# Half chunks of target nodes in a graph layer: one selecting product per edge tile, from a table that holds high and low parts together

## The chip, the cores and the metric

The kernel runs on one core of a Trainium2 chip. The metric is the device time of one execution in microseconds. Before the change the median of three runs is 1239.42 us (1234.01 to 1242.45). The profile comes from one further execution, which took 1238.19 us; its span, from the first recorded instruction to the last, is 1236.3 us.

## The reference, cut to what matters

There are 1250 nodes with 1024 features each, and 40000 edges that are sorted by their target node. The layer adds three things to `x`: an attention over the edges (the graph part), a linear attention over all nodes (the mix part), and then a quantised feed-forward part. The change touches the graph part alone:

```python
x = x @ W_down                              # 1250 x 256
xl = (x @ Wl).reshape(n, H, D); xr = (x @ Wr).reshape(n, H, D)
msg = xl[src] + xr[dst]                     # one row of 256 per edge
act = jnp.where(msg > 0, msg, NEG_SLOPE * msg)
e = jnp.einsum('ehd,hd->eh', act, att)      # four scores per edge
m = jax.ops.segment_max(e, dst, num_segments=n)
p = jnp.exp(e - m[dst])
denom = jax.ops.segment_sum(p, dst, num_segments=n)
alpha = p / (denom[dst] + 1e-16)
out = jax.ops.segment_sum(alpha[..., None] * xl[src], dst, num_segments=n)
```

Each node's edge to itself, which the reference appends to the list, is handled apart. The kernel fetches `xl[src]` by gathering rows, and forms `xr[dst]` by multiplying a table of `xr` with a matrix that has a one where an edge's target is.

## The kernel before, in words

The kernel has five stages, one after the other, with all engines meeting between them: prepare (`prepare`, L196, 0 to 108 us of the span), score (L836, 108 to 661), maxima (L1202, to 705), aggregate (L1490, to 972) and finish (L1866, to the end).

Edges are cut into 313 tiles of 128, nodes into 10 chunks of 125. Since edges are sorted by target, a tile belongs to one chunk, or to two where a chunk's border lies in it. The unit of work is a pair of a tile and a chunk: 313 + 9 = 322 pairs, filled up to 324, worked off as 81 groups of 4. In prepare VectorE finds the pairs: nine counts of the targets below a chunk's border (L781), a product on TensorE that sums them over partitions (`chunk_counts`), and a row of tiny operations (L788 to L800) that give every pair its tile and its chunk. Prepare also normalises `x` (ScalarE, L579) after VectorE's moments, and runs TensorE through ten chunks with `transposes` (L496), `down` (L513 to L515), `xd_transposes` and `left_right` (L540), each a fixed number of chunks behind the one before. ScalarE copies each chunk's `xr` (L611) and its high part (L613, float32r), and GpSimd subtracts to get the low part (L463).

In score, all engines work through the groups in a fixed written order. For a group, GpSimd issues four gathers of 128 rows (L983) into one of five buffers; before it reuses a buffer it waits for VectorE's add of five groups earlier, and for SP's store of the gathered rows. ScalarE makes the selecting matrix (L1076, L1078) from a broadcast row of local target numbers that SP loads. TensorE's `target_rows` (L1006) selects the target rows: for each pair one product with the high part of the chunk's 125 rows and one with the low part, eight of 256 columns per group, into one of two PSUM buffers; it waits for VectorE's add of two groups earlier. VectorE adds the gathered rows (L1155), takes a copy, multiplies (L1162) and reduces (L1163). Between its `target_rows`, TensorE works off 576 units of three products each for the mix part (L1023 to L1025, `panel_units`), spread evenly over the groups, with transposes and small products between them.

In aggregate the same 81 groups are read back (SP) and summed with one-hot matrices made by VectorE (L1761) in TensorE products (L1646, L1648), beside dense work for the mix and feed-forward parts. The maxima and finish stages don't go by groups.

Of the kernel before, what the change touches and what calls it, by code (L numbers as in the profile page):

```python
# [5 lines left out]
ALU = mybir.AluOpType  # L6
# [6 lines left out]
ds = bass.ds  # L13
# [15 lines left out]
NPAIR = -(-(NT + NC - 1) // GP) * GP  # L29
# [18 lines left out]

assert NC * C == N and NJ * PERJ + 1 == NG and NPAIR <= PB * P

# [37 lines left out]
def allocate(nc, ctx):  # L88
# [13 lines left out]
    k.chunk_list = nc.dram_tensor("chunk_list", (PB, P), I32, kind="Internal").ap()  # L102
# [30 lines left out]
    width = max(NC * 2 * HID, NPAIR * EXTW)  # L133
# [5 lines left out]
    k.xr_parts = parts[0:C, 0:NC * 2 * HID].bitcast(F32R).rearrange("p (c s w) -> p c s w", c=NC, s=2)  # L139
# [18 lines left out]
def allocate_late(nc, ctx, k):  # L158

    k.s_load = [ctx.enter_context(nc.semaphore(f"s_load{i}")) for i in range(AGG_SLOTS)]  # L160
    k.agg_gath = ctx.enter_context(nc.sbuf_tensor("agg_gath", [P, AGG_SLOTS, GP, XW], F32))
    k.prob = ctx.enter_context(nc.sbuf_tensor("prob", [P, PB * P, HEADS], F32))
    k.node_iota = ctx.enter_context(nc.sbuf_tensor("node_iota", [P, C], F32))
    k.zeros = ctx.enter_context(nc.sbuf_tensor("zeros", [1, 512], BF16))
# [14 lines left out]
def local_load(sp, k, b):  # L179
# [3 lines left out]
    for part in ROWS_SPLIT:  # L183
        sp.dma_start(k.local_bc[part, b % 2, 0:groups, :].rearrange("p g t -> p (g t)"),
                     flat[:, LB * b * GP * TE:(LB * b + groups) * GP * TE].to_broadcast([part.stop - part.start, groups * GP * TE])
                     ).then_inc(k.s_loc[b % 2], 16)
# [9 lines left out]
def prepare(nc, a, k):  # L196
# [5 lines left out]
    with ExitStack() as ctx:  # L202
# [13 lines left out]
        k.local_bc = nc.alloc_sbuf_tensor_at("local_bc", [C, 2, LB, GP * TE], BF16, offset=rows_at + 8 * KC * P)  # L216
# [21 lines left out]
        zsum = S("zsum", [C, HID])  # L238
# [20 lines left out]
        counts = S("counts", [C, NC - 1])  # L259
        bounds = S("bounds", [P, 2, NC - 1])  # L260
        pair_iota = S("pair_iota", [P, PB])
        chunk_of = S("chunk_of", [P, PB])
        chunk_125 = S("chunk_125", [P, PB])
        cmp9 = S("cmp9", [P, NC - 1])
        nine = S("nine", [P, NC - 1])
        tile_of = S("tile_of", [P, PB])
        tile_i = S("tile_i", [P, PB], I32)
        chunk_i = S("chunk_i", [P, PB], I32)
# [6 lines left out]
        valid = S("valid", [P, PB, TE])  # L275
# [9 lines left out]
        ps_down = ps_d, ps_c  # L285
# [58 lines left out]
        s_lst = sem("s_lst", ctx)  # L344
        s_crow = sem("s_crow", ctx)
# [5 lines left out]
        with nc.Block() as block:  # L351
            @block.sync
            def _(sp):
# [37 lines left out]
                sp.dma_start(chunk_row[:, :], chunk_list.rearrange("(a b) p -> a (b p)", a=1)).then_inc(s_crow, 16)  # L391
# [17 lines left out]
            def _(pool):  # L409
# [11 lines left out]
                nc.gpsimd.iota(part_iota[:, :], pattern=[[1, 1]], base=0, channel_multiplier=-1,  # L421
                               allow_small_or_imprecise_dtypes=True).then_inc(s_const, 1)
                nc.gpsimd.iota(nine[:, :], pattern=[[1, NC - 1]], base=1, channel_multiplier=0,
# [37 lines left out]
                for c in range(NC):  # L461
                    pool.wait_ge(s_hi, c + 1)
                    nc.gpsimd.tensor_tensor(xr_parts[:, c, 1, :], xr[:, c % 2, :], xr_parts[:, c, 0, :].bitcast(F32),  # L463
# [3 lines left out]
            def _(pe):  # L467
# [13 lines left out]
                pe.wait_ge(s_const, 6)  # L481
# [5 lines left out]
                def chunk_counts():  # L487
                    pe.wait_ge(s_cnt, 1)
                    pe.matmul(ps_c[:, 0:NC - 1], ones[0:C, :], counts[:, :], start=True, stop=True).then_inc(s_cntp, 1)
# [10 lines left out]
                def down(c):  # L500
# [5 lines left out]
                    if c == 1:  # L506
                        pe.wait_ge(s_tile, 1)
                    if c >= 2:
                        pe.wait_ge(s_xd, c - 1)
# [34 lines left out]
                for i in range(NC + 4):  # L544
                    for lag, stage in ((0, transposes), (2, down), (3, xd_transposes), (4, left_right)):
# [14 lines left out]
            def _(act):  # L560
# [44 lines left out]
                def copy_lr(c):  # L605
# [7 lines left out]
                    act.activation(xr_parts[:, c, 0, :], xr[:, c % 2, :], ACT.Copy).then_inc(s_hi, 1)  # L613
# [15 lines left out]
                for i in range(2, NC + 4):  # L629
# [10 lines left out]
                    for lag, stage in ((0, copy_xt), (2, copy_xd), (3, copy_xdt), (4, copy_lr)):  # L640
# [4 lines left out]
            def _(v):  # L645
# [93 lines left out]
                def tables(c):  # L739
# [3 lines left out]
                    q.do(v.tensor_tensor(zsum[:, :], xl_keep[:, c, 0:HID], xr[:, c % 2, :], ALU.add))  # L743
                    v.sem_inc(s_rowx, 1)
                    q.do(v.scalar_tensor_tensor(out=zsum[:, :], in0=zsum[:, :], scalar=-1.0, in1=zsum[:, :], op0=ALU.mult, op1=ALU.max))
                    q.do(v.tensor_tensor(zsum[:, :], zsum[:, :], att_b[0:C, :], ALU.mult))
                    q.do(v.tensor_reduce(zred[:, :], zsum[:, :].rearrange("p (a b) -> p a b", b=DH), AX.X, ALU.add))
                    q.do(v.tensor_tensor(self_score[:, c, :], zred[:, :], xl_keep[:, c, HID:XW], ALU.add))

                def pair_lists():  # L750
# [4 lines left out]
                    for b in range(PB):  # L755
                        q.mark(v.tensor_scalar(local_t[:, b, :], rows_df[:, b, :], chunk_125[:, b:b + 1], None, ALU.subtract))
                    q.wait()
                    q.do(v.tensor_copy(local_b[:, :, :], local_t[:, :, :]))
                    v.sem_inc(s_local, 2)
                    q.do(v.tensor_scalar(valid[:, :, :], local_t[:, :, :], 0.0, None, ALU.is_ge))  # L760
                    q.do(v.scalar_tensor_tensor(out=valid[:, :, :], in0=local_t[:, :, :], scalar=float(C), in1=valid[:, :, :],
                                                op0=ALU.is_lt, op1=ALU.mult))
# [1390 lines left out]
```

## Time and profile before

| | |
|---|---|
| median of 3 runs | 1239.42 us (1234.01 to 1242.45) |
| profiled execution | 1238.19 us, span 1236.3 us |
| granted TensorE clock, mean | 0.926 |
| busy share of the span | TensorE products 83%, weight loads 66%, VectorE 73%, ScalarE 50%, GpSimd 32% |
| instructions | TensorE 5061 products, VectorE 1572, ScalarE 1378, GpSimd 399 |
| bytes | 220.79 MB moved, mean 179 GB/s |

The busy shares are means over five stages with different limits, so each stage is read by itself. Products on TensorE are pipelined and their ends are modelled: from the start of one to the start of the next less time passes than one's stated duration.

### The profile page before, as it was taken

The page shows a single profiled execution, that of the slowest core. Times are in us where ns is not written, and L with a number is a line of the kernel's source. Part 1 is how long each engine was busy: PE and PEld are TensorE (multiplying, and loading weights), DVE is VectorE, ACT ScalarE, POOL GpSimd, SP SyncE. Part 2 cuts the span into 40 slices and gives each one's busy share as a digit, 9 for nine tenths or more (in the row PEclk, how much of TensorE's full clock was granted, in tenths as well). Part 3 has the DMA queues.
Part 4 walks back from the last instruction along what each step waited for, and adds up shares of the span by engine and source line. Part 5 has one row for each costly group of instructions (what it writes and reads, how often), then busy time and mean ns, then how long its engine had stood idle before and what let it go on. Part 6 is the DMA issues. An engine that isn't in the chain of part 4 may idle for free. (4 is left out here: it accounts for less than half of the span.)

```text
span 1236.3 us, 16735 instructions
## 1 busy us (share of the span) xinstructions
PE 1027.5 (83%) x5061; PEld 816.7 (66%) x5061; DVE 907.9 (73%) x1572; ACT 614.0 (50%) x1378; POOL 396.1 (32%) x399
## 2 busy tenths in 40 slices
PE   2797399898999989889896569999999698999933
PEld 1686288888898978889894257777778244444412
DVE  6864267667686866677778669999996478887892
ACT  4354255556455655465563347777777223432421
POOL 0214666666666766666630000000000200000000
PEclk9898699899998999899897879999999799999966
DMA  9173677677777777777742486677887253332222
GB/s 240 22 242 107 207 215 247 209 233 226 223 230 228 233 229 244 223 224 232 226 143 76 183 243 193 240 223 239 246 230 231 58 146 87 91 92 67 47 36 33
DMA packets 107995, 220.79 MB, mean 179 GB/s; under 512 B 24331, under 2 KB 56676, under 8 KB 107800
## 3 DMA queue, kind: packets, MB, share of 16 engines
q1 hardware_dynamic: 86391, 153.91, 37.8%
q0 software_dynamic: 20064, 56.35, 20.3%
q10 hardware_dynamic: 1456, 9.46, 2.2%
q8 instruction: 47, 0.77, 0.3%
q14 instruction: 37, 0.30, 0.1%
HBM read 157.22 MB, written 73.01 MB: 186 GB/s over the span
## 5 line engine op out<-in xcount | busy, mean ns | idle before, releaser
L983 POOL DMA_INDIRECT score_gath<-xl_rows,misc x324 | 345.7, 1067 | 183.3 <-issue 96.4
L1023 PE MATMUL score_ps_m<-x_hi,score_w_hi 128*128 128x416 f32 (+1 forms) x576 | 215.2, 374 | 21.4 <-issue 15.0
L1155 DVE TENSOR_TENSOR score_zb<-score_gath,score_ps_x 128x1024 f32<-128x1024 f32 x81 | 98.8, 1219 | 170.7 <-remote 139.9
L1025 PE MATMUL score_ps_m<-x_hi,score_w_lo 128*128 128x416 f32 (+1 forms) x576 | 209.6, 364 | 13.5 <-issue 13.5
L1024 PE MATMUL score_ps_m<-x_lo,score_w_hi 128*128 128x416 f32 (+1 forms) x576 | 209.8, 364 | 11.7 <-issue 11.7
L1646 PE MATMUL agg_ps_o<-agg_gath,agg_hot 128*125 128x256 f32 x648 | 187.2, 425 | 21.6 <-DVE agg_hot L1761 21.1
L1705 ACT ACTIVATE agg_gath<-agg_gath,prob 128x64 f32<-128x64 f32 x648 | 158.2, 338 | 19.5 <-DMA agg_gath<-edge_rows 19.2
L1646 PEld LDWEIGHTS agg_ps_o<-agg_gath,agg_hot 128*125 128x125 f32 x648 | 101.0, 193 | 55.9 <-issue 48.0
L1023 PEld LDWEIGHTS score_ps_m<-x_hi,score_w_hi 128*128 128x128 f32 x576 | 112.8, 196 | 30.5 <-issue 28.8
L1025 PEld LDWEIGHTS score_ps_m<-x_hi,score_w_lo 128*128 128x128 f32 x576 | 112.9, 196 | 19.8 <-issue 18.0
L1024 PEld LDWEIGHTS score_ps_m<-x_lo,score_w_hi 128*128 128x128 f32 x576 | 113.4, 197 | 17.0 <-issue 15.7
L1648 PE MATMUL agg_ps_o<-ext,agg_hot 128*125 128x18 f32 x324 | 119.1, 368 | 0.0
L1083 ACT ACTIVATE score_zb<-score_zb 128x1024 f32<-128x1024 f32 x81 | 85.8, 1059 | 62.0 <-DVE score_zb L1155 49.6
L1006 PE MATMUL score_ps_x<-parts,score_mask_t 125*128 x648 | 98.3, 291 | 17.2 <-issue 11.0
L1976 PE MATMUL fin_ps_y<-mix_w,phi_c 128*125 128x512 f32 x240 | 106.1, 593 | 2.8 <-DVEq L2085 2.8
L1006 PEld LDWEIGHTS score_ps_x<-parts,score_mask_t 125*128 125x128 f32 x648 | 93.0, 197 | 21.9 <-issue 21.0
L1163 DVE TENSOR_REDUCE score_e<-score_zb 128x16 f32<-128x1024 f32 x81 | 98.8, 1220 | 2.8
L1162 DVE TENSOR_TENSOR score_zb<-score_zb,misc 128x1024 f32<-128x1024 f32 x81 | 98.9, 1220 | 0.2
L1976 PEld LDWEIGHTS fin_ps_y<-mix_w,phi_c 128*125 128x125 f32 x240 | 44.8, 187 | 58.9 <-issue 53.6
L1960 POOL DMA_DIRECT2D out<-fin_y x10 | 8.4, 841 | 212.5 <-ACT fin_y L2052 189.2
L58 POOL DMA_DIRECT2D xb_rows<-in_L_mix_bo x10 | 8.9, 890 | 190.7 <-ACT agg_piece L1712 119.4
L1648 PEld LDWEIGHTS agg_ps_o<-ext,agg_hot 128*125 128x125 f32 x324 | 62.3, 192 | 9.9
(323 smaller groups left out, 1690.3 us busy)
## 6 DMA issues: line engine op xcount, KB each, us to landing
edge_rows<-score_gath SPq DMA_DIRECT2D x81, 520.0 KB
agg_gath<-edge_rows SPq DMA_DIRECT2D x81, 520.0 KB, 4.4
local_bc<-local_rows SPq DMA_DIRECT2D x40, 224.0 KB
score_gath<-xl_rows,misc POOLq DMA_INDIRECT x324
xb_rows<-in_x ACTq DMA_DIRECT2D x1, 5000.0 KB, 17.7
phi_c<-phi_rows SPq DMA_DIRECT2D x10, 500.0 KB, 3.8
xb_rows<-in_L_mix_bo POOLq DMA_DIRECT2D x10, 500.0 KB, 7.1
x_bo<-xb_rows SPq DMA_DIRECT2D x10, 500.0 KB
```

Of the source, the lines that this page charges most:

```text
L983: nc.gpsimd.indirect_dma_start(out=gath[:, g % GS, q, :], out_offset=None, in_=xl_rows, in_offset=bass.IndirectOffsetOnAxis(ap=src_idx[:, ...
L1006: m = pe.matmul(ps_x[:, u, q // 2, (q % 2) * HID:(q % 2 + 1) * HID], mask_t[:, u, q * TE:(q + 1) * TE], xr_flat[:, ds(cs[q] * (2 * HID) + ...
L1023: pe.matmul(acc, w_hi[:, i % 2, kk, :], x_hi[:, kk, cols], start=(kk == 0), stop=False)
L1024: pe.matmul(acc, w_hi[:, i % 2, kk, :], x_lo[:, kk, cols], start=False, stop=False)
L1025: mm = pe.matmul(acc, w_lo[:, i % 2, kk, :], x_hi[:, kk, cols], start=False, stop=(kk == KC - 1))
L1155: v.tensor_tensor(zb[:, u, :].rearrange("p (q d) -> p q d", q=GP), gath[:, g % GS, :, 0:HID], ps_x[:, u, :, :].rearrange("p h (q d) -> p ( ...
L1162: own.do(v.tensor_tensor(z, z, att_b[:, :].unsqueeze(1).to_broadcast([P, GP, HID]), ALU.mult))
L1163: own.do(v.tensor_reduce(e16[:, :], zb[:, g % 2, :].rearrange("p (a d) -> p a d", d=DH), AX.X, ALU.add))
L1646: pe.matmul(o_flat[0:C, ds(cs[q] * HID, HID)], lhs.bitcast(F32), gath[:, g % GS, q, 0:HID], start=False, stop=False, skip_group_check=True)
L1648: m = pe.matmul(o_flat[0:C, ds(cs[q] * EXTW + EXTRA, EXTW)], lhs, ext_flat[:, (g * GP + q) * EXTW:(g * GP + q + 1) * EXTW], start=False, s ...
L1705: t = act.activation(part, part, ACT.Copy, scale=k.prob[:, g * GP + q, h:h + 1])
L1976: pe.matmul(ps_y[0:C, half, :], phi_c[:, c % 2, kk, :], mix_w[:, kk, cols], start=(kk == EARLY[c]), stop=False)
```

## The change

Each chunk of 125 nodes is divided into a half of 64 and one of 61. The unit of work is now a pair of a tile and a half chunk: 313 + 19 = 332 pairs, 83 groups. The table of target rows has 20 half chunks; each holds its high parts in partitions 0 to 63 and its low parts in partitions 64 to 127. The selecting matrix has its one twice, in partition p and in 64 + p, so that one product per pair adds high and low. The mask is 128 partitions high, as is the broadcast that SP loads (one transfer where there were two).

To fill that table, each chunk's high and low parts are first written side by side (`xr_both`), four products with shifting matrices on TensorE (`half_rows`) move them to their partitions, and ScalarE copies the result (`copy_halves`). VectorE counts 19 borders in place of 9 and works out chunk, half, first node, size and place of each pair. The aggregate stage still sums by whole chunks and gets a second list of chunk numbers (`chunk_late`). Cut to its core:

```diff
+NS, HALF = 2 * NC, 64
+START = [C * (i // 2) + HALF * (i % 2) for i in range(NS)]
+NPAIR = -(-(NT + NS - 1) // GP) * GP
...
+                def half_rows(c):
+                    pe.wait_ge(s_parts, c + 1)
+                    if c:
+                        pe.wait_ge(s_tcp, c)
+                    else:
+                        pe.wait_ge(s_tile, 1)
+                    for h in range(2):
+                        for i in range(2):
+                            at = HALF * (1 - i)
+                            t = pe.matmul(ps_c[:, h * HID:(h + 1) * HID], k.shift[0:C, h, at:at + P], k.xr_both[:, i, :],
+                                          start=(i == 0), stop=(i == 1))
+                    t.then_inc(s_tm, 1)
...
-                for i in range(NC + 4):
-                    for lag, stage in ((0, transposes), (2, down), (3, xd_transposes), (4, left_right)):
+                for i in range(NC + 5):
+                    for lag, stage in ((0, transposes), (2, down), (3, xd_transposes), (5, half_rows), (4, left_right)):
...
+                    if c:
+                        act.wait_ge(s_tm, c)
+                    act.activation(k.xr_both[:, 0, :], xr[:, c % 2, :], ACT.Copy).then_inc(s_hi, 1)
+
+                def copy_halves(c):
+                    act.wait_ge(s_tm, c + 1)
+                    act.activation(xr_parts[:, 2 * c:2 * c + 2, :].rearrange("p s w -> p (s w)"), ps_c[:, 0:2 * HID], ACT.Copy
+                                   ).then_inc(s_tcp, 1)
...
-                for c in range(NC - 1):
-                    q.do(v.tensor_scalar(scratch[:, :], o.dst_f[:, :], float(C * (c + 1)), None, ALU.is_lt, ALU.add,
-                                         accum_out=counts[:, c:c + 1]))
-                v.sem_inc(s_cnt, 1)
+                def count(first, end):
+                    for i in range(first, end):
+                        q.do(v.tensor_scalar(scratch[:, :], o.dst_f[:, :], float(START[i + 1]), None, ALU.is_lt, ALU.add,
+                                             accum_out=counts[:, i:i + 1]))
+
+                count(0, NC)
                 low_part(2)
                 rms_scale(1)
+                count(NC, NS - 1)
+                v.sem_inc(s_cnt, 1)
                 v.wait_ge(s_cntp, 1)
...
-                        for part in range(2):
-                            m = pe.matmul(ps_x[:, u, q // 2, (q % 2) * HID:(q % 2 + 1) * HID],
-                                          mask_t[:, u, q * TE:(q + 1) * TE],
-                                          xr_flat[:, ds(cs[q] * (2 * HID) + part * HID, HID)],
-                                          start=(part == 0), stop=(part == 1))
+                        m = pe.matmul(ps_x[:, u, q // 2, (q % 2) * HID:(q % 2 + 1) * HID],
+                                      mask_t[:, u, q * TE:(q + 1) * TE], xr_flat[:, ds(cs[q] * HID, HID)], start=True, stop=True)
                     m.then_inc(s_xr, 1)
```

Beside this, both of `down`'s results go to one PSUM buffer, so `down` of a chunk waits for ScalarE's copy of the chunk before; and GpSimd makes the shifting matrices at the start with eight small operations.

## Rows read from the trace of the kernel before

**Rows 1.** Busy time by stretch: length, five engines (with counts), clock, DMA share, GB/s.
```profile
110.00:150.00 40.00, 20.39 (x85) 17.25 (x86) 7.68 (x11) 9.92 (x14) 25.93 (x27) 0.67 0.67 204
150.00:600.00 450.00, 412.66 (x2335) 391.30 (x2334) 322.49 (x432) 251.64 (x387) 295.82 (x275) 0.96 0.75 228
705.00:960.00 255.00, 230.69 (x1158) 181.53 (x1156) 220.46 (x356) 176.91 (x701) 13.86 (x16) 0.96 0.75 225
```

**Rows 2.** The page's costliest groups: busy, mean ns of one, idle before, releaser.
```profile
L983 POOL DMA_INDIRECT score_gath<-xl_rows,misc x324 | 345.7, 1067 | 183.3 <-issue 96.4
...
L1006 PE MATMUL score_ps_x<-parts,score_mask_t 125*128 x648 | 98.3, 291 | 17.2 <-issue 11.0
```

**Rows 3.** Waits of the whole span: total us, times, longest.
```profile
DVE score_zb L1155 <- remote: 139.9, 26, 21.5
...
POOL score_gath L983 <- DVE score_zb L1155: 83.1, 22, 6.6
...
DVE score_zb L1155 <- PE score_ps_x L1006: 22.6, 12, 6.0
```

**Rows 4.** The tile of TensorE's selected rows: min/median/max ns, first and last start.
```profile
L1155 DVE TENSOR_TENSOR score_zb<-score_gath,score_ps_x x81: 1209/1221/1223, 116.0 to 655.0; 128x1024 f32<-128x1024 f32 x81
```

**Rows 5.** Timeline of VectorE, 390 to 414 us: start, duration, line, idle before.
```profile
393.43 1.22 DVE L1155 TENSOR_TENSOR score_zb<-score_gath,score_ps_x 128x1024 f32<-128x1024 f32 x1 [2.80 <-remote]
...
397.93 1.22 DVE L1155 TENSOR_TENSOR score_zb<-score_gath,score_ps_x 128x1024 f32<-128x1024 f32 x1
...
402.42 1.22 DVE L1155 TENSOR_TENSOR score_zb<-score_gath,score_ps_x 128x1024 f32<-128x1024 f32 x1
...
407.87 0.68 DVE L1180 TENSOR_REDUCE w_max<-w_peak 128x1 f32<-128x512 f32 x1
413.03 1.22 DVE L1155 TENSOR_TENSOR score_zb<-score_gath,score_ps_x 128x1024 f32<-128x1024 f32 x1 [4.49 <-remote]
```

**Rows 6.** Timeline of GpSimd in the same stretch.
```profile
395.48 1.71 POOL L983 DMA_INDIRECT score_gath<-xl_rows,misc  x1 [3.37 <-DVE score_zb L1155]
...
411.58 0.94 POOL L983 DMA_INDIRECT score_gath<-xl_rows,misc  x1 [0.30 <-issue]
```

**Rows 7.** Timeline of TensorE in the same stretch.
```profile
399.82 1.11 PE L1006 MATMUL score_ps_x<-parts,score_mask_t 125*128 x8
...
407.58 1.12 PE L1006 MATMUL score_ps_x<-parts,score_mask_t 125*128 x8
408.53 0.35 PE L1023 MATMUL score_ps_m<-x_hi,score_w_hi 128*128 128x416 f32 x1
```

**Rows 8.** Timeline of VectorE, 31.5 to 56 us.
```profile
32.02 0.49 DVE L781 TENSOR_SCALAR_CACHE_REDUCE scratch<-dst_f 125x320 f32<-125x320 f32 x1 [0.19 <-DVE rn L671]
...
36.25 0.49 DVE L781 TENSOR_SCALAR_CACHE_REDUCE scratch<-dst_f 125x320 f32<-125x320 f32 x1
...
39.26 0.17 DVE L788 TENSOR_SCALAR bounds<-ps_c 128x9 f32<-128x9 f32 x1 [0.22 <-DVE rn L671]
39.47 0.17 DVE L789 TENSOR_SCALAR bounds<-bounds 128x9 f32<-128x9 f32 x1
```

**Rows 9.** Timeline of TensorE, 53 to 83 us.
```profile
55.90 1.93 PE L496 MATMUL ps_t<-ident,x_rows 125*128 125x125 f32 x8 [3.56 <-ACT x_rows L579]
...
63.48 1.02 PE L496 MATMUL ps_t<-ident,x_rows 125*128 125x125 f32 x8
...
69.55 1.02 PE L496 MATMUL ps_t<-ident,x_rows 125*128 125x125 f32 x8
```

**Rows 10.** Timeline of TensorE, then GpSimd, at prepare's end.
```profile
99.15 1.95 PE L540 MATMUL ps_lr<-wlr,xd_t 128*125 128x512 f32 x4 [0.29 <-ACT xr L611]
...
101.95 1.96 PE L540 MATMUL ps_lr<-wlr,xd_t 128*125 128x512 f32 x4
...
102.33 0.73 POOL L463 TENSOR_TENSOR parts<-xr,parts 125x256 fp32r<-125x256 f32 x1 [2.06 <-ACT parts L613]
```

**Rows 11.** Timeline of TensorE, the last groups of aggregate, four L1648 rows each.
```profile
955.70 0.36 PE L1648 MATMUL agg_ps_o<-ext,agg_hot 128*125 128x18 f32 x1
...
957.87 0.36 PE L1648 MATMUL agg_ps_o<-ext,agg_hot 128*125 128x18 f32 x1
```

More of the change, by code:

```diff
@@ L47 @@
 EARLY = [KC, 3, 3, 3, 3] + [0] * (NC - 5)
-assert NC * C == N and NJ * PERJ + 1 == NG and NPAIR <= PB * P
+assert NC * C == N and NJ == 8 and NPAIR <= PB * P
 class Tensors:
@@ L182, in local_load @@
     flat = k.local_rows.rearrange("(a r) t -> a (r t)", a=1)
[L183 to L186, printed above, removed]
+    sp.dma_start(k.local_bc[:, b % 2, 0:groups, :].rearrange("p g t -> p (g t)"),
+                 flat[:, LB * b * GP * TE:(LB * b + groups) * GP * TE].to_broadcast([P, groups * GP * TE])
+                 ).then_inc(k.s_loc[b % 2], 16)
 def weight_load(sp, a, k, i):
@@ L258, in prepare @@
         scratch = S("scratch", [C, EC])
-        counts = S("counts", [C, NC - 1])
-        bounds = S("bounds", [P, 2, NC - 1])
+        counts = S("counts", [C, NS - 1])
+        bounds = S("bounds", [P, 2, NS - 1])
         pair_iota = S("pair_iota", [P, PB])
         chunk_of = S("chunk_of", [P, PB])
-        chunk_125 = S("chunk_125", [P, PB])
-        cmp9 = S("cmp9", [P, NC - 1])
-        nine = S("nine", [P, NC - 1])
+        first_of = S("first_of", [P, PB])
+        chunk_c = S("chunk_c", [P, PB])
+        odd = S("odd", [P, PB])
+        place = S("place", [P, PB])
+        size_of = S("size_of", [P, PB])
+        cmp9 = S("cmp9", [P, NS - 1])
+        nine = S("nine", [P, NS - 1])
+        iota_64 = S("iota_64", [P, 1])
         tile_of = S("tile_of", [P, PB])
         tile_i = S("tile_i", [P, PB], I32)
-        chunk_i = S("chunk_i", [P, PB], I32)
+        chunk_i = S("chunk_i", [P, 2 * PB], I32)
         rows_d = S("rows_d", [P, PB, TE], I32)
@@ L488, in chunk_counts @@
                     pe.wait_ge(s_cnt, 1)
-                    pe.matmul(ps_c[:, 0:NC - 1], ones[0:C, :], counts[:, :], start=True, stop=True).then_inc(s_cntp, 1)
+                    pe.matmul(ps_c[:, 0:NS - 1], ones[0:C, :], counts[:, :], start=True, stop=True).then_inc(s_cntp, 1)
                 def transposes(c):
@@ L628, in _ @@
                 normalise(4)
-                for i in range(2, NC + 4):
+                for i in range(2, NC + 5):
                     if i == 4:
@@ L639, in _ @@
                         act.dma_start(flat(k.xb_rows), flat(a["x"])).then_inc(k.s_xb, 16)
-                    for lag, stage in ((0, copy_xt), (2, copy_xd), (3, copy_xdt), (4, copy_lr)):
+                    for lag, stage in ((0, copy_xt), (2, copy_xd), (3, copy_xdt), (4, copy_lr), (5, copy_halves)):
                         if 0 <= i - lag < NC + (stage is copy_xdt):
@@ L755, in pair_lists @@
                     for b in range(PB):
-                        q.mark(v.tensor_scalar(local_t[:, b, :], rows_df[:, b, :], chunk_125[:, b:b + 1], None, ALU.subtract))
+                        q.mark(v.tensor_scalar(local_t[:, b, :], rows_df[:, b, :], first_of[:, b:b + 1], None, ALU.subtract))
                     q.wait()
                     q.do(v.tensor_copy(local_b[:, :, :], local_t[:, :, :]))
-                    v.sem_inc(s_local, 2)
+                    v.sem_inc(s_local, 1)
                     q.do(v.tensor_scalar(valid[:, :, :], local_t[:, :, :], 0.0, None, ALU.is_ge))
-                    q.do(v.scalar_tensor_tensor(out=valid[:, :, :], in0=local_t[:, :, :], scalar=float(C), in1=valid[:, :, :],
-                                                op0=ALU.is_lt, op1=ALU.mult))
+                    for b in range(PB):
+                        q.mark(v.scalar_tensor_tensor(out=valid[:, b, :], in0=local_t[:, b, :], scalar=size_of[:, b:b + 1],
+                                                      in1=valid[:, b, :], op0=ALU.is_lt, op1=ALU.mult))
+                    q.wait()
+                    for b in range(PB):
+                        q.mark(v.scalar_tensor_tensor(out=local_t[:, b, :], in0=local_t[:, b, :], scalar=place[:, b:b + 1],
+                                                      in1=valid[:, b, :], op0=ALU.add, op1=ALU.mult))
+                    q.wait()
+                    v.sem_inc(s_local, 1)
                     q.do(v.scalar_tensor_tensor(out=key_t[:, :, :], in0=rows_df[:, :, :], scalar=1.0, in1=valid[:, :, :],
@@ L995, in chunks_of @@
                     pe.load(regs, chunk_row[0:1, g * GP:(g + 1) * GP])
-                    return [pe.snap(r, min_val=0, max_val=NC - 1) for r in regs]
+                    return [pe.snap(r, min_val=0, max_val=NS - 1) for r in regs]
                 def target_rows(g, cs):
```

86 lines of the change are left out of this document (53 added, 33 removed).

## The prediction, made before the changed kernel ran

> **What bounds the kernel now.** The change touches three of the five stages, so I read the busy time by stretch first. Between 150 and 600 us, the steady part of score, TensorE's products take 412.66 of 450 us at a clock of 0.96, VectorE 322, GpSimd 296 [rows 1]. TensorE looks like the bound. The other views qualify that.
>
> The groups view gives GpSimd's real load: a gather takes 1.067 us, and 96.4 us of "issue" stand between gathers [rows 2]. So 345.7 + 96.4 = 442.1 us are spent issuing, 5.46 us per group of 81. The waits add 83.1 us in 22 pauses, in which GpSimd waits for VectorE's add to free a buffer [rows 3]. Together 525 us, the length of its part of the stage: 6.49 us per group, 3.7 groups from pause to pause, 3.78 us a pause. GpSimd has only 1.03 us per group in hand.
>
> VectorE's add runs 81 times between 116.0 and 655.0 us [rows 4], and it waits mostly for something that the trace calls remote, 139.9 us in 26 waits, and only 22.6 us for TensorE's rows by name [rows 3]. A timeline shows what this is. Adds start at 393.43, 397.93 and 402.42, then none until 413.03. VectorE was free at 407.87 + 0.68 = 408.55 [rows 5], and TensorE's rows for this add were done by about 408.5, where its next product starts [rows 7]. Yet the add begins only when GpSimd's burst of gathers, from 395.48 to 411.58 + 0.94 = 412.52, is over [rows 6]. I read this as: late in a burst, TensorE's signal reaches VectorE late. The pause of GpSimd lets it through, the add frees a buffer, and the next burst starts. It is a cycle of about three groups in 413.03 - 393.43 = 19.6 us. The trace shows the lateness, not its cause.
>
> TensorE meanwhile goes straight on with panel products, so it is also close to its own limit. Score is held by two things of nearly equal pace.
>
> **Part by part.** *Selecting products.* 648 become 83 x 4 = 332: 316 fewer. Eight of them start at 407.58 and the next line at 408.53 [rows 7], so one costs 0.119 us: 316 x 0.119 = 37.6 us of TensorE, some 39 at the clock of 0.96. The weight load of each goes too, under the products. Mask and broadcast have 128 partitions in place of 125 and the same row length, and the loads are one transfer fewer; both lie beside other work, and I cost them at nothing: the mask would have to be late, and TensorE's idle before the selecting products is 17.2 us, mostly issue [rows 2].
>
> *Two more groups in score.* GpSimd issues eight more gathers, 2 x 5.46 = 10.9 us, and SP two more stores.
>
> *What becomes of the 39 us.* If TensorE alone set the pace, all of it would come off. If the cycle of GpSimd did, nothing would, and 83 groups x 6.49 = 538.5 us would be 13.3 more than now. With TensorE faster, its rows come earlier in each burst, while signals are on time, so more adds pass before the late part begins. There are five buffers, so I take a burst of between four and five groups. A pause costs 3.78 us: four groups per pause give 83 x (5.46 + 0.945) = 531.6 us, +6; five give 83 x (5.46 + 0.756) = 515.9, -9. At 4.6, 83 x 6.28 = 521.4: **-4 us**, with ends of -39 and +13.
>
> *VectorE's chain in prepare.* Ten more counts of 320 columns: eight pitches from 32.02 to 36.25 [rows 8], 0.529 us each, 5.3 us. Before, a low part and a scale stood between the last count and the bounds, which waited just 0.22 us [rows 8] for the summing product; now nine counts stand last and the round trip through TensorE is bare, from 0 to 1 us, say 0.5. Seven more tiny operations at 0.2 us (39.26 to 39.47) [rows 8] are 1.4, and the marks run closer: 1.3. The sum is 7.1 us. It goes through to the end, since TensorE's transposes at 55.90 had been waiting 3.56 us for ScalarE's normalising [rows 9], which follows this chain.
>
> *half_rows.* From there TensorE sets the pace: one chunk per 69.55 - 63.48 = 6.07 us [rows 9], with its products end to end. Four products of 256 columns, 4 x 0.119 = 0.48 us, join each of seven such rounds: 3.4 us. That `down` now uses one buffer costs nothing: ScalarE's copy of the chunk before has the transposes and `left_right` between to finish in.
>
> *The end of prepare.* In the last rounds no other products cover the trip from `left_right` over ScalarE's copies and GpSimd's subtraction back to TensorE. `left_right` of the last chunk started at 101.95; the subtraction of the chunk before it runs 102.33 to 103.06 [rows 10], and `half_rows` must wait for that and take 0.48: 1.6 us more for each of two rounds, 3.3 us. ScalarE's wait for `half_rows` stands behind nothing that TensorE needs sooner. GpSimd's eight small operations come at the start, while it has nothing due. Prepare in all: 7.1 + 3.4 + 3.3 = **+14 us**, from 10 (counts partly behind the moments' loads, tail half hidden) to 17 (round trip 1, 0.5 us more for each late round).
>
> *Aggregate.* Two more groups. The last ones, with no other work beside them, take 957.87 - 955.70 = 2.17 us each [rows 11]; the mean with all work is 255 / 81 = 3.15 [rows 1]. Two groups cost 4.3 to 6.3, **+5 us**. The list of chunk numbers is fetched in maxima, hidden behind other loads; bare it would be a few us. Maxima and finish don't change.
>
> The sum is +14 - 4 + 5 = +15 us on the profiled 1238.2 us: 1253. The median of the runs shown is 1.2 us higher, which changes nothing at this precision.
>
> **Rivals.** *TensorE paces score.* For it: it is busy 92% of the steady stretch, and its rows end about when VectorE comes free. Against: the adds wait 139.9 us for remote and 22.6 for rows [rows 3]. The score stage gives the full 39 us back: 14 - 39 + 5 = -20, about 1218. It decides if adds pass through GpSimd's bursts once rows are early. GpSimd's own 83 x 5.46 = 453 us would allow it. The weight loads, busy 391.30 of 450 us [rows 1], point the same way. The Trainium skill (Perfetto Trace Analysis, "Identifying the Most-Contended Engine") judges TensorE by the busy share of its weight loads, not of its products, and says to improve the most occupied engine first; by it this rival would be the forecast. The trace's 87% agrees that TensorE is the fullest, but not that it alone paces. Chance 0.22.
>
> *Longer bursts.* Six or seven groups between pauses: 83 x (5.46 + 3.78/7) = 498 us, -27; with six -21. Net -8 to -2, or 1230 to 1236. That asks adds to pass late in a burst, where now they wait. Chance 0.22.
>
> *The cycle stays as it is.* Three to four groups per pause, as TensorE's rows are held up by signals and not by work: +13, in all +32, or 1270. For it: the rows behind the 413.03 add were late by more than the change saves in a group (4.5 us against 0.5). Against: the gain adds up over groups. Chance 0.15.
>
> *Forecast,* four to five groups: 1243 to 1264 with the bounds of prepare and aggregate. Chance 0.38. The rest, 0.03, is that prepare's additions hide or bite much more than I think.
>
> **How the numbers follow.** About 1%, 12 us, is what can be told from no change. Faster by that (below 1227) is the first rival: 0.22. Within 1% (1227 to 1252) are the longer bursts and the lower 0.14 of the forecast: 0.36. Slower has the other 0.24 of it, the unchanged cycle, and the rest: 0.42. The range from 1220 to 1268 leaves out about half of each outer case, 0.2 in all.
>
> **What would show it.** In the changed trace: the first gather starts near 123 us in place of 109. Selecting products: four per group in about 0.48 us, 332 in all. Score from first to last gather 521 us, pauses of GpSimd near 18, not 22, and VectorE's remote waits still the largest of its waits. The transposes that stood at 55.90 stand near 63, and rounds last 6.5 us. Aggregate is 5 us longer. I am wrong if GpSimd's pauses vanish or if TensorE starts to wait for VectorE's adds with the stage shorter by 30 us or more; wrong on the other side if the pitch of the adds stays at 6.5 us; and wrong in prepare if its end comes before 118 or after 126.

## The result, and the profile after

The changed kernel takes 1254.24 us (median of 10 runs, 1250.52 to 1258.73) against 1239.15 us of the kernel before (10 runs): 15.1 us longer. The ratio over the runs is 1.0132 with a 95% interval from 1.0108 to 1.0157; the quotient of the medians is 1.0122, and the ratios below are of the first kind. The forecast was 1253 us. The profiled execution of the changed kernel took 1258.06 us with a span of 1256.3, so it is 3.8 us above its median, and its sums come out some 4 us too high. The experiments ran on several chips, on which the median of the kernel before lay between 1223.7 and 1236.1 us; each is therefore read by its ratio to the kernel before on its own chip.

The stages, read from the starts and ends of their first and last operations in the two traces:

| stage | before, us | after, us | difference |
|---|---|---|---|
| prepare, to the first gather | 109.0 | 125.9 | +16.9 |
| score, first gather to last add | 546.0 | 543.8 | -2.2 |
| last add to the first product of aggregate | 56.1 | 53.1 | -3.0 |
| aggregate, first to last product | 247.1 | 252.7 | +5.6 |
| from there to the end | 278.1 | 280.8 | +2.7 |

The third and the fifth row are of work that the change leaves alone. In these two traces and those of e1 to e6 they lie between 53.1 and 56.3 us and between 278.0 and 280.8 us, in kernels of both kinds: I read them as differences between executions.

What became of TensorE's relief is best seen in the stretches of score from the first gather to the last add: length, busy time of TensorE, its weight loads, VectorE, ScalarE and GpSimd with counts, granted clock, DMA share and GB/s. The first row is of the kernel before.

```profile
108.98:655.00 546.02, 480.08 (x2676) 452.45 (x2676) 368.02 (x492) 292.17 (x449) 345.69 (x324) 0.94 0.71 219
```

The second is of the changed kernel:

```profile
125.87:669.70 543.83, 457.17 (x2360) 424.65 (x2360) 375.57 (x502) 296.08 (x455) 350.42 (x332) 0.90 0.72 224
```

316 products are gone, TensorE is busy for 23 us less, and the stage is 2 us shorter. The rest went into a lower granted clock, 0.90 in place of 0.94, on an engine that now stands still for 87 us of the stage and not 66.

Two of the page's groups (busy, mean ns, idle before) and then three rows of the waits (total us, times, longest) of the changed kernel, which answer to [rows 2, 3]:

```profile
L1040 POOL DMA_INDIRECT score_gath<-xl_rows,misc x332 | 350.4, 1055 | 182.3 <-issue 102.8
...
L1062 PE MATMUL score_ps_x<-parts,score_mask_t 128*128 x332 | 58.1, 297 | 15.8 <-ACT score_mask_t L1132 8.9
```

```profile
DVE score_zb L1209 <- remote: 125.4, 24, 24.0
...
POOL score_gath L1040 <- DVE score_zb L1209: 76.6, 21, 6.7
...
DVE score_zb L1209 <- PE score_ps_x L1062: 21.9, 8, 5.1
```

GpSimd issues as before, 1.06 us a gather, and still waits for VectorE's adds in 21 pauses. VectorE's waits are still mostly remote, nearly six times as long as those for rows. Half of the selecting products are gone, and hardly any of the waits that set the pace.

One turn of the cycle in the changed kernel, first VectorE, then GpSimd, TensorE, ScalarE and SP (start, duration, line, idle before and releaser), answers to [rows 5 to 7]:

```profile
454.47 1.22 DVE L1209 TENSOR_TENSOR score_zb<-score_gath,score_ps_x 128x1024 f32<-128x1024 f32 x1 [3.69 <-remote]
...
469.20 1.22 DVE L1209 TENSOR_TENSOR score_zb<-score_gath,score_ps_x 128x1024 f32<-128x1024 f32 x1 [0.71 <-PE score_ps_x L1062]
...
473.52 0.68 DVE L1234 TENSOR_REDUCE w_max<-w_peak 128x1 f32<-128x512 f32 x1
480.14 1.22 DVE L1209 TENSOR_TENSOR score_zb<-score_gath,score_ps_x 128x1024 f32<-128x1024 f32 x1 [5.94 <-remote]
```

```profile
456.52 1.20 POOL L1040 DMA_INDIRECT score_gath<-xl_rows,misc  x1 [3.67 <-DVE score_zb L1209]
...
477.14 0.95 POOL L1040 DMA_INDIRECT score_gath<-xl_rows,misc  x1 [0.31 <-issue]
482.19 1.70 POOL L1040 DMA_INDIRECT score_gath<-xl_rows,misc  x1 [4.10 <-DVE score_zb L1209]
```

```profile
470.43 0.60 PE L1094 MATMUL score_ps_t<-ident,score_v_t 128*125 128x128 f32 x4
...
472.58 0.63 PE L1062 MATMUL score_ps_x<-parts,score_mask_t 128*128 x4
...
477.79 0.53 PE L1094 MATMUL score_ps_t<-ident,score_v_t 128*125 128x128 f32 x2 [2.29 <-issue]
```

```profile
477.14 0.60 ACT L1178 ACTIVATE score_v_rows<-score_ps_t 125x512 f32<-125x512 f32 x1 [4.95 <-remote]
```

```profile
457.49 0.32 SPq L993 DMA_DIRECT2D edge_rows<-score_gath  x1
```

From 454.47 to 480.14 there are four adds in 25.7 us, 6.42 us each; before, it was three in 19.6 [rows 5]. The rows for the add at 480.14 were done by 473.2 and VectorE was free at 474.2, but the add starts only after GpSimd's burst of sixteen gathers, which ends at 478.09. The relief bought one more group per turn, and as the burst is one group longer, the pace hardly moves: 6.42 us in this turn, against 6.49 in the mean of before.

Two things show that it is TensorE's signal that is late. SP, which waits for the same gathers as the add, issued its store of this group (the 52nd, as is the add) at 457.49, so the gathered rows had long landed; so it is, by 15 us or more, with every add that waits for remote in the traces of both kernels. And ScalarE's copy of transposed rows, whose only wait is for TensorE's transposes, starts at 477.14, though they were done at 470.43 + 0.60 = 471.03. TensorE pays for this too: its next transposes wait for that copy to end, at 477.14 + 0.60 = 477.74, and start at 477.79 after 2.29 us without work.

In prepare, VectorE's chain and TensorE's rounds (answering to [rows 8, 9]) and the last rounds (to [rows 10]):

```profile
33.11 0.49 DVE L825 TENSOR_SCALAR_CACHE_REDUCE scratch<-dst_f 125x320 f32<-125x320 f32 x1 [0.19 <-DVE rn L707]
...
46.21 0.18 DVE L835 TENSOR_SCALAR bounds<-ps_c 128x19 f32<-128x19 f32 x1 [0.77 <-PE ps_c L507]
```

```profile
64.09 1.93 PE L514 MATMUL ps_t<-ident,x_rows 125*128 125x125 f32 x8 [5.43 <-ACT x_rows L608]
66.62 0.55 PE L529 MATMUL ps_d<-wd_hi,x_hi 128*125 128x256 f32 x1 [0.60 <-ACT xd L622]
...
74.75 1.02 PE L514 MATMUL ps_t<-ident,x_rows 125*128 125x125 f32 x8
...
81.30 1.02 PE L514 MATMUL ps_t<-ident,x_rows 125*128 125x125 f32 x8
...
114.47 0.73 PE L569 MATMUL ps_c<-xr_both,shift 125*128 125x256 f32 x4 [1.45 <-POOL xr_both L481]
...
118.92 0.74 PE L569 MATMUL ps_c<-xr_both,shift 125*128 125x256 f32 x4 [1.01 <-POOL xr_both L481]
```

The transposes that stood at 55.90 now stand at 64.09, and TensorE had waited longer for them. The rounds from 74.75 on take 6.55 us in place of 6.07. In the last ones `half_rows` waits for GpSimd's subtraction, with the next `left_right` behind it. The first round stands out. Busy times and clock, of the round and then of the 24 products of `down` in it:

```profile
64.09:74.75 10.66, 10.06 (x47) 8.68 (x47) 4.88 (x9) 6.68 (x15) 0.74 (x1) 0.63 0.00 0
66.62:71.87 5.25, 5.25 (x25) 5.25 (x25) 4.40 (x9) 3.23 (x7) 0.74 (x1) 0.50 0.00 0
```

The same products of `down` in the kernel before:

```profile
57.48:61.11 3.63, 3.63 (x27) 3.63 (x26) 2.98 (x5) 3.60 (x9) 0.74 (x1) 0.79 0.00 0
```

The round takes 10.66 us; before, the same round took 63.48 - 55.90 = 7.58 us [rows 9]. A granted clock of 0.50 is the lower of the two levels, 1.2 GHz. `down` ran at it from end to end in the changed kernel, and only in part before.

### The profile page after: what moved, and what is told of

Same layout as the page of the kernel before. It is cut to its first block and busy times, and to the rows that moved or that the text cites. A ratio compares the mean times of both kernels' runs of the same rounds, so it can differ in the third digit from the quotient of the medians.

```text
span 1256.3 us, 16031 instructions
## 1 busy us (share of the span) xinstructions
PE 1021.3 (81%) x4809; PEld 801.7 (64%) x4809; DVE 925.7 (74%) x1618; ACT 627.1 (50%) x1410; POOL 404.1 (32%) x415
## 5 line engine op out<-in xcount | busy, mean ns | idle before, releaser
L1040 POOL DMA_INDIRECT score_gath<-xl_rows,misc x332 | 350.4, 1055 | 182.3 <-issue 102.8
L1077 PE MATMUL score_ps_m<-x_hi,score_w_hi 128*128 128x416 f32 (+1 forms) x576 | 220.4, 383 | 17.6 <-issue 11.5
L1079 PE MATMUL score_ps_m<-x_hi,score_w_lo 128*128 128x416 f32 (+1 forms) x576 | 214.9, 373 | 17.2 <-issue 17.0
L1078 PE MATMUL score_ps_m<-x_lo,score_w_hi 128*128 128x416 f32 (+1 forms) x576 | 213.9, 371 | 15.3 <-issue 15.1
L1209 DVE TENSOR_TENSOR score_zb<-score_gath,score_ps_x 128x1024 f32<-128x1024 f32 x83 | 101.2, 1219 | 160.7 <-remote 125.4
L1701 PE MATMUL agg_ps_o<-agg_gath,agg_hot 128*125 128x256 f32 x664 | 191.3, 425 | 21.3 <-DVE agg_hot L1817 20.9
L1761 ACT ACTIVATE agg_gath<-agg_gath,prob 128x64 f32<-128x64 f32 x664 | 162.3, 337 | 22.3 <-DMA agg_gath<-edge_rows 22.0
L1077 PEld LDWEIGHTS score_ps_m<-x_hi,score_w_hi 128*128 128x128 f32 x576 | 117.0, 203 | 26.1 <-issue 22.7
L1078 PEld LDWEIGHTS score_ps_m<-x_lo,score_w_hi 128*128 128x128 f32 x576 | 117.0, 203 | 16.9 <-issue 15.3
L1062 PE MATMUL score_ps_x<-parts,score_mask_t 128*128 x332 | 58.1, 297 | 15.8 <-ACT score_mask_t L1132 8.9
L1811 DVE TENSOR_TENSOR agg_gath<-agg_gath,prob 128x512 f32<-128x512 f32 x83 | 57.4, 692 | 17.1 <-DMA agg_gath<-edge_rows 12.1
```

The source lines that it names most:

```text
L1040: nc.gpsimd.indirect_dma_start(out=gath[:, g % GS, q, :], out_offset=None, in_=xl_rows, in_offset=bass.IndirectOffsetOnAxis(ap=src_idx[:, ...
L1077: pe.matmul(acc, w_hi[:, i % 2, kk, :], x_hi[:, kk, cols], start=(kk == 0), stop=False)
L1078: pe.matmul(acc, w_hi[:, i % 2, kk, :], x_lo[:, kk, cols], start=False, stop=False)
L1079: mm = pe.matmul(acc, w_lo[:, i % 2, kk, :], x_hi[:, kk, cols], start=False, stop=(kk == KC - 1))
L1209: v.tensor_tensor(zb[:, u, :].rearrange("p (q d) -> p q d", q=GP), gath[:, g % GS, :, 0:HID], ps_x[:, u, :, :].rearrange("p h (q d) -> p ( ...
L1701: pe.matmul(o_flat[0:C, ds(cs[q] * HID, HID)], lhs.bitcast(F32), gath[:, g % GS, q, 0:HID], start=False, stop=False, skip_group_check=True)
```

## The experiments

My theory was that GpSimd's bursts and pauses pace score, with TensorE's signals to VectorE arriving late in a burst. The main rival was that TensorE's products pace it. A third question was why the signals are late, and a fourth what prepare's share would be if it were ordered otherwise.

**The parts of the change, one by one.** First the two extra groups alone, on the kernel before:

```diff
-NPAIR = -(-(NT + NC - 1) // GP) * GP
+NPAIR = 332
```

> The kernel before with 83 groups in place of 81; the two extra groups hold fill pairs alone, all else is as before. If GpSimd's cycle of bursts and pauses paces score, the two groups cost their full pitch there, 2 x 6.49 = 13 us, and 4 to 6 us in aggregate: in all +17 to +19, near 1257. If TensorE's work paces score, the two groups add only their selecting products there, 2 x 8 x 0.119 = 2 us, and with the aggregate +6 to +8, near 1246.

Measured: 1.0121 (1.0061 to 1.0182), 15.0 us. The last add moved from 655.0 [rows 4] to 667.8, and with a first gather at 110.1 score is 557.7 us, 11.7 longer. With aggregate's share that is a little under what the cycle asks and twice what TensorE's few products would cost: the groups pay GpSimd's pitch, as its own stretch, from the first gather to the end of the last, grew by 15.5 us (541.3 against 525.8).

Second, TensorE's relief alone, on the kernel before (the low part's product is left out):

```diff
-                        for part in range(2):
+                        for part in range(1):
...
-                                          start=(part == 0), stop=(part == 1))
+                                          start=True, stop=True)
```

> The kernel before with the low part's selecting product left out (the target rows are then of high parts only): TensorE's relief alone, without the half chunks, the two groups or the work in prepare. If GpSimd's cycle paces score, the burst grows from 3.7 to between four and five groups and the stage gains 81 x (6.49 - 6.28) = 17 us at most, more likely 5 to 17: 1222 to 1234. If TensorE paces it, the gain is 35 to 39 us: 1200 to 1204. If nothing in score depends on TensorE, no change.

Measured: 0.988 (0.9818 to 0.9942), 14.8 us less. Score is 531.1 us, 15 less. 324 products are gone and some 38 us of TensorE's work with them; 15 come through. GpSimd pauses 19 times and not 22, so its bursts are longer, as forecast, and its stretch is 516.6 us, 9.2 less; the other 5.8 come off the drain from the last gather to the last add.

Third, the relief taken back from the changed kernel:

```diff
+                        for _ in range(2):
-                        m = pe.matmul(ps_x[:, u, q // 2, (q % 2) * HID:(q % 2 + 1) * HID],
+                            m = pe.matmul(ps_x[:, u, q // 2, (q % 2) * HID:(q % 2 + 1) * HID],
```

> The changed kernel with each selecting product issued twice over, the second writing what the first wrote: TensorE gets its 332 products and weight loads back, about 39 us of work, all else is as changed. If GpSimd's cycle paces score and TensorE's relief bought only a little, the time grows by 0 to 10 us, to 1254 to 1264. If TensorE paces score, it grows by 30 to 39 us, to some 1285 to 1293.

Measured: 1.0184 (1.0121 to 1.0248) of before, where the changed kernel is at 1.0132: some 6 us for 332 products and their weight loads. The two intervals overlap, so that the 6 us may be less or nothing; 39 us, a ratio of 1.0447, lies far outside. That TensorE alone paces the stage is out. Together e1 and e3 say what the change does to score: +11.7 - 15 = -3.3 us, and -2.2 was measured.

**GpSimd out of the way.** Half of the gathers, in both kernels; the other two tiles of a buffer keep old rows:

```diff
-                    for q in range(GP):
+                    for q in range(GP if g < GS else GP // 2):
                         nc.gpsimd.indirect_dma_start(
```

> The kernel before, where GpSimd issues two gathers per group in place of four from the sixth group on (the other two tiles of the buffer keep old rows): its own time per group falls from 5.46 to 2.7 us. If GpSimd's cycle paces score, the stage falls to what the next engine allows: TensorE's 413 us of work in 450 scaled to the whole stage, about 490 to 505 us in place of 546 from the first gather to the last add, so a gain of 40 us or more, to 1200 or less. If TensorE paces it already, the stage stays within 10 us.

> The changed kernel with the same two gathers per group. With GpSimd out of the way TensorE's relief of about 39 us should show in full: score should be shorter than that of the kernel before with half gathers by about 25 to 39 us (two more groups cost some of it). If the two score stages come out alike, TensorE's products never were what would be next, and VectorE or something else is.

Measured: 0.9441 (0.9357 to 0.9526) for the kernel before and 0.931 (0.9228 to 0.9392) for the changed one. The busy times from 150 to 550 us (columns as above), of the kernel before with half gathers:

```profile
150.00:550.00 400.00, 400.00 (x2438) 395.98 (x2437) 337.06 (x452) 263.31 (x407) 177.54 (x145) 1.00 0.70 222
```

and of the changed kernel with half gathers:

```profile
150.00:550.00 400.00, 391.45 (x2286) 385.48 (x2285) 365.25 (x491) 282.57 (x435) 190.18 (x157) 0.98 0.76 241
```

Here TensorE does pace the first: busy for 400 of 400 us at full clock. Score is 464.0 us (last add at 573.6) and in the changed kernel 428.3 (553.1): 35.7 us less, even with two more groups. Both lie below the 490 to 505 us expected for the first, which were reckoned at the clock of 0.96. The relief of some 39 us is real, and comes out nearly whole once half of GpSimd's gathers are out of the way. VectorE's remote waits are gone in both but for one at the start of the stage (the line is of the kernel before):

```profile
DVE score_zb L1155 <- remote: 18.0, 1, 18.0
```

ScalarE's remote waits, which in the trace of before are these, are gone from both traces with half gathers altogether:

```profile
ACT score_k_rows L1124 <- remote: 62.6, 10, 11.2
...
ACT kv L1119 <- remote: 27.5, 3, 10.6
...
ACT score_v_rows L1124 <- remote: 8.2, 4, 5.4
```

These copies, too, wait for TensorE alone.

**Issuing or traffic.** The kernel before with as many gathers of a quarter of the bytes (the rest of a buffer keeps old rows):

```diff
+                    parts_of = 1 if g < GS else 4
+                    table = xl_rows.rearrange("n (a w) -> (n a) w", a=parts_of)
...
-                            out=gath[:, g % GS, q, :], out_offset=None, in_=xl_rows,
+                            out=gath[:, g % GS, q, 0:XW // parts_of], out_offset=None, in_=table,
```

> The kernel before, where from the sixth group on every gather fetches 65 numbers of a row in place of 260 (the rest of the buffer keeps old rows): as many gathers to issue, a quarter of their bytes. If it is GpSimd's issuing that holds the signals and paces the cycle, a gather still takes about 1 us, VectorE's remote waits stay over 100 us and the time stays within 10 us of before. If it is the traffic of the gathers, the remote waits vanish and the time falls toward that of half the gathers, 1156.

Measured: 1.0008 (0.9968 to 1.0048). The queue that carries the gathers moves 26.00 MB, before 56.35, a gather takes the same time (the page's queues and groups), and the remote waits stay (the waits):

```profile
q0 software_dynamic: 15200, 26.00, 13.2%
...
L985 POOL DMA_INDIRECT score_gath<-xl_rows,misc x324 | 343.2, 1059 | 178.1 <-issue 94.9
```

```profile
DVE score_zb L1157 <- remote: 131.5, 23, 23.7
```

So it is the number of gathers, or of their rows, and not the bytes that they carry. Which of the two counts, and whether the issuing or the landing, no run tells apart.

**Shorter bursts.** GpSimd waits for a more recent add (`+ 3` in e8):

```diff
-                        pool.wait_ge(s_z, g - GS + 1)
+                        pool.wait_ge(s_z, g - GS + 2)
```

> The changed kernel, where GpSimd waits for the add of four groups earlier in place of five before it fills a buffer, so that its bursts are shorter. If the cycle paces score and each pause costs some 3.5 us, the pauses become more frequent, about one to three groups: score +15 to +40 us, in all 1270 to 1295. If pauses only take up slack that TensorE leaves, the pitch of the adds stays at 6.4 us and the time at 1254 within 4 us. If short bursts keep signals on time, pauses could shrink and the time could fall below 1254.

> The changed kernel with GpSimd waiting for the add of three groups earlier. If shorter bursts keep signals on time, the pauses shrink further and the drain gets another 5 us shorter: 1228 to 1238. If three buffers leave GpSimd waiting for the plain chain of rows, add and buffer, the pauses grow by about 1 us per group: 1250 to 1320.

> The kernel before with GpSimd waiting for the add of four groups earlier in place of five. The same edit took some 13 us off the changed kernel, 8 of them in pauses and 5 in the drain after the last gather. If that comes of the cycle of bursts and signals, which both kernels have, the gain here is alike: 1223 to 1230 beside 1236 to 1239. If it needs the time that the change freed on TensorE, the gain is small, 0 to 5 us.

Measured: the changed kernel with four buffers 1.0035 (1.0009 to 1.0062), with three 1.0033 (0.9993 to 1.0074), the kernel before with four 0.9886 (0.98 to 0.9972). The likelier of my expectations for e6, that shorter bursts cost 15 to 40 us, was wrong: they save about 12 us, and by the ratio 14 in the kernel before (10 by the medians). Neither expectation for e8 came, a further gain or a loss. The waits of the changed kernel with four buffers, then with three:

```profile
DVE score_zb L1209 <- remote: 105.8, 20, 18.1
...
POOL score_gath L1040 <- DVE score L1211: 75.9, 32, 5.2
```

```profile
POOL score_gath L1040 <- DVE score L1211: 56.4, 25, 4.6
DVE score_zb L1209 <- remote: 54.6, 16, 12.4
```

The remote waits shrink with the burst, from 125.4 us, though three buffers give no fixed figure: with them and prepare changed as below, VectorE's remote waits are 85.3 us in the changed kernel (e11) and 108.1 in the kernel before (e12), where four buffers left 109.7 (e7). Fewer buffered groups also leave less to drain: from the last gather to the last add it is 13.7 us with five buffers, 8.5 with four and 5.8 with three. With fewer buffers GpSimd idles no more than before, so the depth of five did not hide anything; it only let the bursts grow. From four to three buffers the time no longer changes.

**Prepare put in another order.** In the changed kernel with four buffers, the counts and the pair arithmetic move behind the last moments, and the sum over partitions and GpSimd's gathers of the pair lists follow them:

```diff
-                count(0, NC)
                 low_part(2)
                 rms_scale(1)
-                count(NC, NS - 1)
-                v.sem_inc(s_cnt, 1)
-                v.wait_ge(s_cntp, 1)
...
                 moments(2)
...
+                count(0, NS - 1)
+                v.sem_inc(s_cnt, 1)
+                low_part(5)
+                tables(0)
+                tables(1)
+                low_part(6)
+                v.wait_ge(s_cntp, 1)
```

> The changed kernel with four buffers as in e6, and with VectorE's border counts and the pair arithmetic moved behind the last moments in prepare (the gathers of the pair lists and the sum over partitions move with them). By the prediction's account of prepare the chain from 33 to 50 us, of which some 14 us are counts, bounds and pairs, then lies beside TensorE's rounds: the first gather starts 8 to 13 us earlier than in e6 and the time is 1228 to 1233. If TensorE was not waiting for that chain, or VectorE becomes the bound of the rounds, 1238 to 1245.

Measured: 0.9933 (0.9896 to 0.9969), 1.0 per cent below the same kernel without it (1.0035), 12.5 us of 1224.8. The first gather:

```profile
111.55 0.96 POOL L1045 DMA_INDIRECT score_gath<-xl_rows,misc  x1 [2.54 <-POOLq L363]
```

It starts at 111.55 in place of 125.26 in e6. So VectorE's counts and pair arithmetic were costly because they stood ahead of TensorE's rounds. The move takes along the counts that the kernel before has too: there it brings the first gather from 109.0 to 104.9 us (e12, below). With both kernels so ordered, prepare is still 6.3 us longer in the changed one.

**Both kernels with both edits.** Late counts and three buffers:

> The changed kernel with the late counts of e10 and GpSimd's wait three groups back as in e8. The two edits act on different stages, so their gains should add: 1.0033 of before less the 1.0 per cent that the late counts gave, 0.992 to 0.996. If the earlier start of score only meets another limit, it stays near e8's 1.003.

> The kernel before with the same two edits (its nine counts behind the last moments, GpSimd's wait three groups back): the same treatment without half chunks. If GpSimd's pace is still what bounds score, the half chunks' relief of TensorE buys little and their two groups and their work in prepare still cost: this kernel is faster than e11 by 5 to 20 us, at 0.975 to 0.99 of before. If with the late signals mended TensorE paces score, e11 gains its relief and the two come out within 4 us of each other, or e11 ahead.

Measured: 0.9903 (0.9878 to 0.9928) for the changed kernel, 0.9869 (0.9838 to 0.99) for the kernel before: 1224.18 and 1216.9 us on one chip, 7.3 us apart, toward the low end of what GpSimd's pace was to give; the intervals just overlap. The two edits' gains add in the changed kernel, a little better than expected. Both beat both original kernels, and the half chunks still don't pay: score is 528.3 us (111.2 to 639.4) with them and 521.1 (104.9 to 625.9) without, though the second is of an execution 8.5 us below its median. For the kernel before, the two edits add little to what four buffers alone gave, 0.9886.

## Why the prediction was right, and where a step missed

The medians differ by 15.1 us, where +15 was forecast. The terms were less near than their sum.

**Prepare, +14.** It is 16.9 us between the two profiled executions, and 15.5 in the mean of more traces: the first gather starts at 109.5 us in six traces of kernels with the prepare of before (109.0, 110.1, 109.9, 109.6, 109.3, 109.3) and at 125.0 in five with the changed one (125.9, 124.0, 124.8, 125.3, 124.9). Of the two executions, VectorE's chain began 33.11 - 32.02 = 1.1 us later, ahead of every operation that the change adds to it; the rest of its delay, 64.09 - 55.90 - 1.1 = 7.1 us, is the forecast's sum, with 0.77 us of waiting for TensorE's sum in place of the 0.5 taken. That it fits to the tenth is luck: in the mean, the transposes start at 63.4 us in five traces of the changed prepare and at 55.8 in three of the other, 7.6 later. The term that was mis-sized is `half_rows`, with what I took for granted under it, rounds with their products end to end at the full clock: 0.48 us per round holds for the later rounds (6.55 against 6.07), but the first one took 10.66 us against 7.58. TensorE had stood for 5.43 us ahead of it in place of 3.56, and the products of `down` then took 5.25 us at the lower clock in place of 3.63. Another 0.60 us is the wait of `down` for ScalarE's copy, costed at nothing. The cover that I had named failed, since ScalarE came to that copy only at 66.01: in its written order it stands behind the normalising, which waits for VectorE's chain, and the copies of the transposes. The excess varies: in e1 and e3, with the old prepare, the round took 8.7 us, and in the five traces with the new one 9.6 to 11.1. The last part, from the transposes at 94.41 (before 81.69) to the first gather, is 4.2 us longer, where two late rounds were to cost 3.3 and three covered `half_rows` 1.4. (Three slips in the sums change nothing: twice 1.6 is 3.2, six groups per pause give -20 and not -21, and the upper end by the bounds named is 1267, not 1264.)

**Score, -4.** The sum was near (-2.2), but not by its own steps. I took 4.6 groups per pause and 18 pauses; the trace has 83 / 21 = 4.0. GpSimd's stretch was therefore 530.1 us from the first gather to the end of the last, 4.3 longer than before, not the 521 that I named. What made up for it I had not counted: the drain from the last gather to the last add fell from 20.2 to 13.7 us, 6.5 less. That the two misses nearly cancel is luck, though a shorter drain does go with the relief: it is 14.4 us in e3, and 16.4 to 20.2 in before, e1, e2 and e9. The mechanism is as forecast, but weaker: the relief lengthens the bursts by a fraction of a group, and GpSimd's pitch falls from 6.49 to 6.39 us, where 6.28 was forecast. The sign of being wrong that I had named, a pitch of the adds that stays at 6.5, was put badly, as 6.49 was GpSimd's pitch: the adds' own went from (655.0 - 116.0) / 80 = 6.74 us to 6.55 (132.8 to 669.7, 82 steps).

**Aggregate, +5.** It is 5.6, between the bounds of 4.3 and 6.3.

**The rivals.** TensorE as the only pace is refuted by e2 and e3. The Trainium skill (Perfetto Trace Analysis, "Identifying the Most-Contended Engine") takes the busy share of the weight loads, beside the share of peak rate, for TensorE's measure and would have the fullest engine mended first. Here the weight loads fell from 452 to 425 us of the stage, and the stage from 546.0 to 543.8; without the two groups, e3's relief gave 15 us of 38. So in this stage the measurement decides against it: the fullest engine was not the one that set the pace. Longer bursts of six or seven groups between pauses did not come. The unchanged cycle is out as a price, +13 for score, and as a reason, since e3's 15 us show that relief does count. It was the nearest rival, though: 4.0 groups per pause lie on the border between its three to four and the forecast's four to five, and GpSimd's stretch came out 4.3 us longer, not 4 shorter.

Why TensorE's signals come late is not settled. That the gathers bring it about by their number is shown (half of the gathers: gone; a quarter of their bytes: unchanged; shorter bursts: less), but not the path by which they do so.

## What to carry to other kernels

Count an engine's busy time, the gaps between its instructions and its pauses together before taking it for idle: GpSimd was busy for 32% of the kernel's span, and yet it had only 1 us per group to give. Work taken from the fullest engine shows only if the next limit is further off than the saving, and what is charged for it elsewhere, here 15 us in prepare and 5 in aggregate, is paid in full. And buffers that let a producer run ahead aren't free where its bursts hold up others: try one or two fewer.

## What the runs showed of the hardware that I had not expected

Fewer buffers made a gather pipeline faster: about 1 per cent with four in place of five, in both kernels.

TensorE's signals reach ScalarE late too, and through it stop TensorE itself: ScalarE's remote waits were 98.3 us in the trace of before, and none with half of the gathers.

VectorE's product of two operands in SBUF lengthens GpSimd's gathers. In the changed kernel, the product (VectorE's timeline), and two gathers (GpSimd's), of which the first starts beside the product and the second after it:

```profile
460.08 1.22 DVE L1216 TENSOR_TENSOR score_zb<-score_zb,misc 128x1024 f32<-128x1024 f32 x1
```

```profile
460.52 1.60 POOL L1040 DMA_INDIRECT score_gath<-xl_rows,misc  x1 [0.30 <-issue]
462.43 0.94 POOL L1040 DMA_INDIRECT score_gath<-xl_rows,misc  x1 [0.30 <-issue]
```

In the trace of before, 49 of the 78 gathers that started during this product (L1162) took over 1.3 us and 2 of the other 246, where the median is 0.95. The add (L1155), whose second operand is in PSUM, lengthened none of 53. The end tells more than the length: in both traces, a gather that starts up to about 1 us into the product ends 0.82 us after it, but for a few that start with it (460.52 + 1.60 = 462.12, after 460.08 + 1.22 = 461.30). The subtraction that makes `score_w_lo` (L1176), also with two operands in SBUF, does the same, but gathers start late in it and lose 0.3 us at most.

The Trainium skill (SBUF — State Buffer, "SBUF: two separate sides") describes a port pair that VectorE and GpSimd share under an exclusive lock, which VectorE's operations with two SBUF inputs take against a GpSimd operation that reads SBUF. The trace agrees with it: the gathers look held until the product ends. Beyond the median of 0.95, the 51 long gathers take 32.5 us of the stage's GpSimd time, which no run here tried to win back.
